# One dense chunk per body in blocks 3 to 5 of a graph network, the rest hosted by two later passes, and bodies that begin the next one's first work

## The diff under test

- In blocks 3 to 5 a body hosts one chain (h = 0), in block 2 still two. The 28 dense chunks that blocks 3 and 4 no longer take are hosted, two per body, by the seven bodies of the L1B pass and the seven of the attribute pass. In these two passes TensorE interleaves the turn of the next rows and the transposes of the scan with the two chains' matmuls.
- At the end of a body TensorE already turns the next body's first rows, ScalarE copies them, VectorE begins the next body's chain 0 and GpSimd stages the next body's first indices; the last body of blocks 0, 1 and 5 is peeled for that.
- The chain's weights move to the end of their buffer. The keep factors of S_R1 no longer have a ring of seven slots but the shared one of three, so their load waits for the scan of two chunks earlier.

```diff
--- before.py
+++ after.py
...
-        SUMI = sb("SUMI", [P, TILES], I32)
+        SUMI = sb("SUMI", [P, TILES + TPC], I32)
...
-        CW = CHAIN[:, 0:STEPS * (2 * P + 2)].rearrange("p (l n) -> p l n", l=STEPS)
-        CIN, CFAC, CX, COUT = (CHAIN[:, STEPS * (2 * P + 2) + k * 2 * COLS:STEPS * (2 * P + 2) + (k + 1) * 2 * COLS]
-                               .rearrange("p (h n) -> p h n", h=2) for k in range(4))
-        CKIND = CHAIN[:, STEPS * (2 * P + 2) + 8 * COLS:STEPS * (2 * P + 2) + 9 * COLS].bitcast(BF16).rearrange("p (h n) -> p h n", h=2)
-        assert STEPS * (2 * P + 2) + 9 * COLS <= 2 * UN * COLS
+        CW_AT = 2 * UN * COLS - STEPS * (2 * P + 2)
+        CW = CHAIN[:, CW_AT:2 * UN * COLS].rearrange("p (l n) -> p l n", l=STEPS)
+        CIN, CFAC, CX, COUT = (CHAIN[:, k * 2 * COLS:(k + 1) * 2 * COLS].rearrange("p (h n) -> p h n", h=2) for k in range(4))
+        CKIND = CHAIN[:, 8 * COLS:9 * COLS].bitcast(BF16).rearrange("p (h n) -> p h n", h=2)
+        assert 9 * COLS <= CW_AT and UN * COLS <= CW_AT
...
-        RING = {0: "dense", 2: "dense", 4: "dense", S_L1A: "norm", S_R1: "dense", S_R2: "wide", S_FIN: "norm"}
+        RING = {0: "dense", 2: "dense", 4: "dense", S_L1A: "norm", S_R1: None, S_R2: "wide", S_FIN: "norm"}
...
-        def gather(pool, G, n_staged, kk, u, specs):
-
-
-            def stage(w):
-                hold(pool, turned, G * ECH + kk * UN + w + 1)
-                for n, (_, _, index) in enumerate(specs):
-                    ins = pool.tensor_copy(IST[:, w, n, :], index[:, bass.ds((kk * UN + w) * TPC, TPC)])
-                ins.then_inc(idx_staged, 1)
-            if u == 0:
-                stage(0)
+        def stage_indices(pool, G, kk, w, specs):
+
+            hold(pool, turned, G * ECH + kk * UN + w + 1)
+            for n, (_, _, index) in enumerate(specs):
+                ins = pool.tensor_copy(IST[:, w % UN, n, :], index[:, bass.ds((kk * UN + w) * TPC, TPC)])
+            ins.then_inc(idx_staged, 1)
+
+        def gather(pool, G, n_staged, kk, u, specs, own=True, more=False):
+
+
+            if u == 0 and own:
+                stage_indices(pool, G, kk, 0, specs)
             hold(pool, idx_staged, n_staged * ECH + kk * UN + u + 1)
             for n, (dest, table, _) in enumerate(specs):
                 for t in range(TPC):
-                    if n == len(specs) - 1 and t == TPC - 1 and u + 1 < UN:
-                        stage(u + 1)
+                    if n == len(specs) - 1 and t == TPC - 1 and (u + 1 < UN or more):
+                        stage_indices(pool, G, kk, u + 1, specs)
                     pool.indirect_dma_start(dest(u, t), None, table, bass.IndirectOffsetOnAxis(IST[:, u, n, t:t + 1], 0)).then_inc(rows_in[u], 16)
...
+        CH_FIRST = (4 * BODIES, 0)
+        CH_BODIES = (10 * BODIES, 4 * BODIES)
+
         def chains(b):
-            return (0,) if isinstance(b, int) and b == BLOCKS - 1 else (0, 1)
+            return (0, 1) if isinstance(b, str) or isinstance(b, int) and b == 2 else (0,)
         def chain_place(b, m, kk, h):
-            n = (b * 2 + m - 4) * BODIES + kk
-            chunk = n + 6 * BODIES if isinstance(b, int) and b == BLOCKS - 1 else n * 2 + h
-            return n, chunk
+            if isinstance(b, str):
+                n = kk + (8 if h == 0 else 2) * BODIES + (BODIES if b == "ATTR" else 0)
+            else:
+                n = (b * 2 + m - 4) * BODIES + kk
+            return n, n + CH_FIRST[h]
+
+        def chain_loads(b, m, kk, h):
+            n, _ = chain_place(b, m, kk, h)
+            return n + 2 if isinstance(b, str) else n + 1
+
+        def kinds_before(b, m, kk):
+
+            n, _ = chain_place(b, m, kk, 0)
+            if isinstance(b, str):
+                return n * 4 + 4 - 6 * BODIES * 2
+            return n * 4 + 4 if len(chains(b)) == 2 else n * 2 + 2 + 2 * BODIES * 2
...
-            chain_fetch(sp, chunk + len(chains(b)), h)
+            chain_fetch(sp, chunk + 1, h)
...
+                    last = alone and m == 1
+                    with eng.Fori(0, BODIES - 1 if last else BODIES) as kk:
+                        body(b, m, kk, fused[m], first, scored, True)
+                    if last:
+                        body(b, m, BODIES - 1, fused[m], first, scored, False)
...
             summed(4)
-            with eng.Fori(2, BLOCKS - 1) as b:
+            begin(2)
+            layers(2, (True, True))
+            with eng.Fori(3, BLOCKS - 1) as b:
                 layers(b, (True, True))
             layers(BLOCKS - 1, (True, False))
...
+            for h, carried in enumerate((8 * BODIES, 2 * BODIES)):
+                hold(sp, dx_out[h], CH_OUT + 16 * carried)
+                hold(sp, dx_in[h], CH_IN + 48 * (carried + 1))
             barrier(sp, 8)
             pipeline(sp, BODIES, (0, lambda kk, u, c: load_residual(sp, 0, kk, u)), (3, lambda kk, u, c: sums_sp(sp, sums(S_L1A), kk, u)))
             barrier(sp, 9)
-            edge_bodies(sp, lambda kk, u: sums_sp(sp, sums(S_L1B), kk, u))
+            for h, carried in enumerate((8 * BODIES, 2 * BODIES)):
+                chain_fetch(sp, carried + CH_FIRST[h], h)
+
+            def chain_part(b, kk, u, more=True):
+                if u in (0, 1):
+                    chain_kinds_sp(sp, b, 0, kk, u)
+                if u in (5, 6) and more:
+                    chain_sp(sp, b, 0, kk, u - 5)
+
+            def l1a_sp(kk, u):
+                chain_part("L1A", kk, u)
+                sums_sp(sp, sums(S_L1B), kk, u)
+            edge_bodies(sp, l1a_sp)
...
+                chain_part("ATTR", kk, u, not isinstance(kk, int))
...
+                    gather(pool, 2 * b + m + 1, 2 * b + m + 1, kk, u, [(lambda u, t: GA[:, u, t, 0, :], TAB[m], SUMI)], False, ahead)
+            unet(pool, lambda S: None, lambda b, m: table_done(pool, 2 * b + m), lambda b: stage_indices(pool, 2 * b + 1, 0, 0, [(None, None, SUMI)]), body, lambda n: None, 4)
...
-                layer_act_0(act, L, kk, 0)
...
+                    if ahead:
+                        layer_act_0(act, L, kk + 1, 0)
                     for h in chains(b):
                         chain_store(act, b, m, kk, h)
                     return
...
-            edge_bodies(act, lambda kk, u: sums_act(act, sums(S_L1B), kk, u, TAB[1]))
-            edge_bodies(act, lambda kk, u: sums_act(act, sums(S_ATTR), kk, u, TABW[0][:, C:2 * C], factor=FACI))
+
+            def carried(b, S, table, factor=None):
+                with act.Fori(0, BODIES) as kk:
+                    for u in range(UN + 1):
+                        for h in chains(b):
+                            chain_act(act, b, 0, kk, h, u)
+                        if u > 0:
+                            sums_act(act, sums(S), kk, u - 1, table, factor=factor)
+                    for h in chains(b):
+                        chain_store(act, b, 0, kk, h)
+            carried("L1A", S_L1B, TAB[1])
+            carried("ATTR", S_ATTR, TABW[0][:, C:2 * C], FACI)
...
-                turn(pe, L + 1, kk, 0)
...
+                        turn(pe, L + 1, kk + 1, 0)
...
-            def turned_sums(G, S, kk, u):
-                turn(pe, G, kk, u, half=True)
-                sums_pe(pe, sums(S), kk, u)
-            edge_bodies(pe, lambda kk, u: turned_sums(G_L1A, S_L1B, kk, u))
-            edge_bodies(pe, lambda kk, u: turned_sums(G_ATTR, S_ATTR, kk, u))
+            def turned_sums(b, G, S):
+                with pe.Fori(0, BODIES) as kk:
+                    turn(pe, G, kk, 0, half=True)
+                    for u in range(UN + 1):
+                        for h in chains(b):
+                            chain_pe_1(pe, b, 0, kk, h, u)
+                        if u > 0:
+                            sums_pe(pe, sums(S), kk, u - 1)
+                        for h in chains(b):
+                            chain_pe_2(pe, b, 0, kk, h, u)
+                        if u + 1 < UN:
+                            turn(pe, G, kk, u + 1, half=True)
+            turned_sums("L1A", G_L1A, S_L1B)
+            turned_sums("ATTR", G_ATTR, S_ATTR)
...
-                    for h in chains(b):
+                    for h in chains(b)[1:]:
                         chain_begin(v, b, m, kk, h)
                     for u in range(UN + 1):
                         for h in chains(b):
                             chain_dve(v, b, m, kk, h, u)
+                            if u == UN and h == 0 and ahead:
+                                chain_begin(v, b, m, kk + 1, 0)
                         if u < UN:
                             layer_dve(v, L, kk, u)
                             if fused:
                                 sums_dve(v, sums_behind(b, m), kk, u, updated=(x_updated, L * ECH))
                     return
...
+                if ahead and not first:
+                    dense_dve_0(v, b, m, kk + 1, 0)
+
+            def begin(b):
+                if late(b):
+                    chain_begin(v, b, 0, 0, 0)
+                elif b > 0:
```

(66 more changed lines are left out.)

## The program it belongs to

```python
def mp_block(bi, x, src, dst, ew, emask, n_nodes):     # six blocks, two layers each
    for l in range(2):
        msg = jnp.where(emask[:, None], ew[:, None] * x[src], 0.0)
        agg = segment_sum(msg, dst, n_nodes)
        h = jax.nn.relu(jnp.concatenate([x, agg], -1) @ W1[bi, l] + b1[bi, l])
        x = x + (h @ W2[bi, l] + b2[bi, l])
    return x, ew
# stage 0: blocks 0 to 2 with a top-k pool (x = x[perm] * topv) after 0 and 1, block 3, then
#          blocks 4 and 5, each after x = zeros(sizes[j]).at[perms[j]].set(x)
x = _layernorm(x + gnn0(x))
# stage 1: h = segment_sum(relu(segment_sum(x[src], dst))[src], dst)
x = _layernorm(x + gnn1(x))
# stage 2: nbr_r = segment_sum(edge_attr, dst) / deg; two layers relu([h, sum(h[src])/deg, nbr_r] @ W + b)
x = _layernorm(x + gnn2(x))
# stage 3: normalised weighted sum over the edges
x = _layernorm(x + gnn3(x))
```

## Baseline

| | |
|---|---|
| time, median of 3 | 9082.07 us (9075.61 to 9082.17) |
| profiled execution | 9079.7 us, its span 9077.7 us |
| granted TensorE clock, mean | 0.864 |
| PE busy | 6665.0 us (73%) |
| DVE busy | 4567.5 us (50%) |
| POOL busy | 4449.0 us (49%) |
| ACT busy | 3095.2 us (34%) |
| chain that ended last | PE 49%, issue 16%, POOL 16%, DVE 8% |

### Profiler output for the unedited kernel

The page is one execution under the profiler, slowest core; times in us unless marked ns, Lnnn a source line. Parts: engine busy times, 40 slices in busy tenths (PEclk is TensorE's granted clock), DMA queues, the critical chain, the costliest instruction groups (busy, mean ns, idle before and its releaser), DMA issues.

```text
span 9077.7 us, 126984 instructions
## 1 busy us (share of the span) xinstructions
PE 6665.0 (73%) x23020; PEld 3305.0 (36%) x23020; DVE 4567.5 (50%) x7132; ACT 3095.2 (34%) x6766; POOL 4449.0 (49%) x5110
## 2 busy tenths in 40 slices
PE   5677757734999516999999999988853467766973
PEld 1222223212333213444444444433441353345752
DVE  6632343156543476667557666754362362036652
ACT  0033322202434202444444444443330244335751
POOL 0177747702544104554646555575517277732556
PEclk9899978966999757999999999999965579987985
DMA  0144433206654106455445444543232544344541
GB/s 21 45 136 136 131 96 78 45 10 170 164 144 118 58 18 157 106 127 131 109 106 143 117 109 121 137 110 94 70 88 64 126 126 133 104 122 147 180 123 41
DMA packets 1469558, 967.25 MB, mean 107 GB/s; under 512 B 1042925, under 2 KB 1170519, under 8 KB 1469185
## 3 DMA queue, kind: packets, MB, share of 16 engines
q1 hardware_dynamic: 792472, 560.64, 22.2%
q10 hardware_dynamic: 551498, 270.96, 10.2%
q0 software_dynamic: 125440, 134.09, 8.0%
HBM read 680.27 MB, written 292.73 MB: 107 GB/s over the span
## 4 chain that ended last, share of the span: by engine, by line
PE 49%; issue 16%; POOL 16%; DVE 8%; ACT 3%; DMA 2%; SPq 2%; ACTq 2%; DVEq 1%; POOLq 1%
POOL SCR L389 12%; PE pH L422 6%; PE pY L431 5%; PE pH L423 5%; PE pDY L569 4%; PE pDH L558 4%; PE pSE L569 3%; PE pSC L558 2%; PE pGA L404 2%; PE pA L348 2%; DVE SA L328 2%; POOL LKR L389 2%; POOL out L1110 1%; PE pY L610 1%; PE pDH L478 1%
## 5 line engine op out<-in xcount | busy, mean ns | idle before, releaser
L389 POOL DMA_INDIRECT SCR<-sums,IST x2744 | 2816.9, 1027 | 878.1 <-issue 643.2
L380 POOL COPY IST<-SUMI 128x4 int32 x784 | 219.0, 279 | 2469.4 <-DMA sums<-SAT 1488.6
L348 PE MATMUL pA<-IDENT,SA 64*128 64x64 f32 x3528 | 468.1, 265 | 600.7 <-DVE SA L328 405.6
L577 DVE SCALAR_TENSOR_TENSOR SCR<-pDY,SCR 128x512 f32<-128x512 f32 x448 | 336.4, 751 | 967.7 <-PE pDY L569 966.2
L437 ACT ACTIVATE sGA<-pGA 128x512 f32<-128x512 f32 x588 | 350.8, 597 | 1231.3 <-PE pGA L404 1089.4
L404 PE MATMUL pGA<-IDENT,SCR 128*128 128x128 f32 x2940 | 493.4, 295 | 363.1 <-DMA SCR<-sums,IST 244.9
L448 DVE SCALAR_TENSOR_TENSOR X<-pY,WED,X 128x512 f32 x588 | 440.5, 749 | 546.9 <-PE pY L431 546.7
L422 PE MATMUL pH<-X,WED 128*128 x1176 | 641.0, 627 | 65.0 <-ACT sGA L437 64.9
L348 PEld LDWEIGHTS pA<-IDENT,SA 64*128 64x128 f32 x3528 | 341.7, 165 | 913.2 <-issue 913.2
L404 PEld LDWEIGHTS pGA<-IDENT,SCR 128*128 128x128 f32 x2940 | 381.9, 151 | 721.4 <-issue 718.4
L431 PE MATMUL pY<-sH,WED 128*128 128x512 f32 x1176 | 623.3, 612 | 28.4 <-ACT sH L443 28.4
(11 more groups left out here) (276 smaller groups left out, 12024.5 us busy)
## 6 DMA issues: line engine op xcount, KB each, us to landing
SCR<-edge_factors SPq DMA_DIRECT2D x980, 128.0 KB
SCR<-dense_and_x_cols SPq DMA_DIRECT2D x394, 256.0 KB, 2.8
dense_and_x_cols<-SCR ACTq DMA_DIRECT2D x392, 256.0 KB, 2.9
sums<-SAT ACTq DMA_DIRECT2D x735, 128.0 KB, 2.7
SCR<-sums SPq DMA_DIRECT2D x735, 128.0 KB
SCR<-dense_factors SPq DMA_DIRECT2D x396, 128.0 KB, 3.3
SCR<-sums,IST POOLq DMA_INDIRECT x2744
SK<-keep_row SPq DMA_DIRECT2D x539, 64.0 KB
```

The lines of the kernel that those rows point to most:

```text
L348: ins = nc.tensor.transpose(pA[:, t * C:(t + 1) * C], SA[0:C, SLOT[u], t * P:(t + 1) * P], IDENT[0:C, 0:C])
L389: pool.indirect_dma_start(dest(u, t), None, table, bass.IndirectOffsetOnAxis(IST[:, u, n, t:t + 1], 0)).then_inc(rows_in[u], 16)
```

## Expected

Blocks 2 to 5, where the change acts, were taken as set by TensorE's own order, GpSimd's gathers close behind. The sum 9082 - 292 + 153 + 50 - 60 = 8933 us gave a forecast of 8935 us, range 8845 to 9015.

## Timing with the edit

Run time went down by 1.7%.

The changed kernel takes 8920.74 us (median of 4, 8914.07 to 8930.97) against 9082.12 us (also four runs now): a ratio of 0.9827, 95% interval 0.9812 to 0.9842, or 161 us less. Its profiled execution has a span of 8918.6 us, 159.1 us less than before.

A forecast was written before the change was run, and what follows sets the result against it.

The forecast's parts named there:

- Removing one chain from a body: Blocks 3 and 4: four layers go from two chains a body to one, 402 to about 329 us each, 292 us removed.
- The two hosting passes: L1B and attribute passes, hosting 28 chunks at full clock: about 33 and 120 us longer, 153 us added.
- The way to a slower kernel: Hosting passes stay at half clock: 615 us more, about 9395 us in all; slower by over 0.2% had chance 0.06.
- Their new length: L1B and attribute passes with hosted chains: 293 + 285 = 578 us.
- The old length: L1B and attribute passes before the change: 260 us and about 165 us.
- The second norm pass loses its prefetch: Second norm pass, about 255 us: own-row load waits behind a keep load held for a scan, about 50 us added.
- the loop of load, turn, addition and scan: Second norm pass: a round takes some 6 us against 5 before.
- Bodies that begin the next one's work: Over 84 bodies: a wait of under 1 us saved per body, 60 us counted, partly hidden behind GpSimd.

## Looking back

### Why the prediction was right, and where it missed

The forecast was 8935 us, from 8845 to 9015, and the time is 8920.74 us. Its sum was 9082 - 292 + 153 + 50 - 60 = 8933.

**The main cause** of the gain is the new place of 28 dense chunks, each carried as a "chain" of 16 matmuls. They left four layers (blocks 3 and 4) that TensorE sets, where it was busy 93% of the time, and went to two later passes where it was idle about half of the time or more. With the starts ahead undone, so that mainly the placement is left, the four layers take 1309.7 us against 1611.0 before, 301 us less, and TensorE is busy 331 us less in them (1172.8 against 1503.8). Hosting the chunks costs 122 us: with the hosted chains left out, the three passes from L1B (the pass that gathers and sums again) to the second norm pass take 817.2 us, with them 939.6. So the placement is worth 301 - 122 = 179 us. The starts ahead, by which a body begins the next one's first work, are worth another 84 us: with them undone the kernel took 9004.34 us against 8920.74. Against these two gains stands a loss of 92 us in the second norm pass, from a load order that came along with the change: with the seven slots of the keep factors given back the kernel took 8828.51 us. Together 179 + 84 - 92 = 171 us, against 161 measured (9082.12 - 8920.74), or 166 by the later runs of the kernel before (9086.42).

**Removing one chain from a body saves 73 us a layer, 292 us in all.** Right. In the changed kernel the four layers take 1287.4 us, 323.6 less than before; about 22 us of that belong to the starts ahead, which leaves 301, or 75 us a layer.

**The two hosting passes cost 153 us more, because TensorE's clock rises to full there.** Right in mechanism, 31 us too high in size: 122 us. The clock is 1.00 in the middle of both passes where it was 0.50 before, and falls back to 0.50 when the chains are left out. The way to a slower kernel, 9395 us, rested on the clock staying low, and did not happen. The Trainium skill, on the page "TensorE: Matmul & The Clock Gate" ("What's actually happening"), says that "the default state is throttled, and activity releases the throttle"; the two passes agree with it, 0.50 where TensorE was busy 32 and 49% of the time without the hosted chains, 1.00 at about 94% with them. The misestimate lies in the old length of the passes. Their new length, from the first gather of the first to the first turn of the second norm pass, was forecast as 293 + 285 = 578 us and is 578.7; a body takes 39 us, as forecast. The old length was taken as 260 + 165 = 425 us and was 449.8, and it is 457.7 in the changed kernel without its hosted chains. The transposes of the scan between the hosted matmuls are part of the low price: with them grouped behind, the kernel took 8948.5 us, 28 us more.

**The second norm pass loses its prefetch and costs 50 us more.** Right in mechanism, but the term was mis-sized: 92 us. Giving the keep factors (the row that the scan multiplies by) their seven slots back took the kernel from 8920.74 to 8828.51 us. The forecast put the loop of load, turn, addition and scan at some 6 us a chunk against 5; over the whole pass it is 7.0 against 5.1 before, and in the middle of the pass the trace has 7.9 us from turn to turn. It is made of 0.98 us from the scan's end to the issue of the own rows, because the keep load is issued first, 3.06 us from that issue to the turn, 1.38 us from the turn's start to the addition's, 1.20 us from there to the scan's start and the scan of 1.28 us: 7.90 us. With the seven slots the same two turns are 5.69 us apart and the turns of the whole pass 5.0. The row load comes late because SyncE, holding the keep load for the scan, has not issued it yet. The page "DMA: Bandwidth & Descriptors" of the Trainium skill ("Anatomy of one DMA — SWDGE (gpsimd) path") states that a semaphore wait happens on the issuing sequencer before dispatch, and this trace agrees: the keep load is issued 0.21 us after the end of the scan that it is held for, and the row load behind it 0.98 us after that end.

**Bodies that begin the next one's work save under 1 us each, 60 us in all.** The mechanism was right and the size low: 84 us. The forecast counted one wait of under 1 us at each boundary of two bodies. The boundary read in a layer with two chains had two for TensorE: 0.72 us for the new chain's start and 0.82 us for ScalarE's copy of the turned rows, which stood behind the issue of two chain stores, 0.88 us long. One wait of 0.31 us is left, so the boundary gives 1.2 us. Layers with one chain gave 1.7 to 6.3 us each, those ahead of layer 4 together 28 us; that GpSimd hides part of the gain, as the forecast had it, was not tested.

The misses nearly cancel: 31 + 24 + 9 us too pessimistic in three terms, 42 us too optimistic in the norm pass, which makes 22 us; the time lies 12 us below the sum of 8933 and 14 below the forecast of 8935. That the forecast came this close is in part luck, since errors of 31 and 42 us stood against each other. The 10 us between 22 and 12 are not accounted for in full: the two hosting passes without their chains take 8 us more than before (457.7 against 449.8), and medians of two sets of runs of the same kernel differ by 4 us (9082.12 and 9086.42).

### What to carry to other kernels

Work that costs its full time in a stage set by TensorE costs much less in one where TensorE idles at half clock: here 301 us left and 122 us came back. When a buffer is shared for that purpose, look at what its former user loses; a prefetch ring cut from seven slots to three cost 92 us, and giving it its slots back, with one wait moved ahead of the pass, regained them. At a loop's edge, look at what stands ahead of the critical operation in each engine's own order; the issue of two stores held a copy, and with it TensorE, for 0.8 us.

### What had not been expected of the hardware

The price of hosted work came out at about a third of its busy time on TensorE, 122 against 353 us, lower than was forecast: it filled time in which TensorE had waited, 158.3 of 240 us for gathered rows in the first of the two passes, and the clock rose with it. In the L1B pass without hosted chains TensorE was busy 76.72 of 240 us with 372 matmul instructions at half clock; with them it was busy 207.87 of 220 us with 686, the added ones of 512 columns, at full clock; hosting in this pass and the next together added 122 us. And a wait on SyncE cost more than its own load's delay: a keep load of 64 KB, held for a scan, made TensorE's turns in the middle of the pass wait about 3.3 us each (105.1 us in 32 waits between 7020 and 7260 us) for 128 KB of rows issued behind it, though the slot of these rows is free from the turn seven chunks earlier on.
